# One more split step a tile, and its low halves dealt out anew between VectorE and GpSimd

## The diff under test

In 30 of the 32 tiles (the first two have a list of their own) event 4 turns from native to split, with its low half on VectorE; event 1's low half goes from GpSimd to VectorE, and event 12's from VectorE to GpSimd. The rings of high and low halves get one buffer more each, so that a tile still goes once around them. The gathers for a later block begin at event 36 of a block, where it was 30.

```diff
-TILE_EVENTS = "FVR0F0FV0HTVWFF"
+TILE_EVENTS = "FWR0W0FV0HTVVFF"
 FIRST_EVENTS = "FFR0F0FF0FKTWFF"
 FIRST_TILES = 2
...
-NSPLIT = 9
-NLOW = 8
+NSPLIT = 10
+NLOW = 9
 NPROD = 10
...
 LAY_OUT_AT = {27: (0,), 34: (1, 2)}
-GATHER_AT = {30: 0, 54: 2}
+GATHER_AT = {36: 0, 54: 2}
 GATHER_END = 30
```

## The program it belongs to

```python
e = stack([tbl_f[ids[:, f]] for f in range(39)], axis=1)          # 1024 x 39 x 16
z0 = einsum('bid,bjd->bdij', x0, x0).reshape(B, D, F0 * F0)       # layer 0
cur0 = relu(einsum('bdk,kl->bld', z0, W0))                        # 128 maps
next_h, direct0 = split(cur0, 2, axis=1)
z1 = einsum('bid,bjd->bdij', x0, next_h).reshape(B, D, F0 * Fk)   # layer 1
cur1 = relu(einsum('bdk,kl->bld', z1, W1))
z = sum(concatenate([direct0, cur1], axis=1), axis=-1)
h = relu(concatenate([z, dense_ctx], axis=1) @ W_top1 + b_top1)
y = relu(h @ W_top2 + b_top2) @ W_top3
```

## The kernel as it stood

| what | value |
|---|---|
| time, median of 3 runs | 785.91 us (778.32 to 790.67) |
| the profiled execution: time | 785.77 us |
| the profiled execution: span | 783.8 us |
| TensorE matmuls, busy | 765.1 us (98%) |
| VectorE, busy | 679.3 us (87%) |
| GpSimd, busy | 551.9 us (70%) |
| ScalarE, busy | 483.1 us (62%) |
| DMA queue that spreads the rows, share of 16 engines | 91.3% |
| granted TensorE clock, mean | 0.998 |

### Its profile

One profiled execution on the slowest core, in us unless ns is written; L12 is line 12 of the kernel. 1 busy time (PEld: TensorE's weight loads), 2 busy tenths in 40 slices (PEclk: granted clock), 3 DMA queues, 4 the chain that ended last, 5 costly groups with the idle time before them and its releaser, 6 DMA issues.

```text
span 783.8 us, 10619 instructions
## 1 busy us (share of the span) xinstructions
PE 765.1 (98%) x2938; PEld 503.8 (64%) x2938; DVE 679.3 (87%) x642; ACT 483.1 (62%) x669; POOL 551.9 (70%) x420
## 2 busy tenths in 40 slices
PE   6889999999999999999999999999999999999998
PEld 5745566676666676666666666566666667666665
DVE  7787999979898899989899787888999889998885
ACT  1555566676666567666666675557766657766642
POOL 6777478887888878787787877778787883433243
PEclk9999999999999999999999999999999999999999
DMA  8499798979999999997999899999999979899892
GB/s 279 110 244 266 221 245 235 241 195 229 254 268 232 200 243 246 248 257 198 261 226 249 197 199 217 218 230 236 230 239 248 264 206 265 221 239 248 203 257 69
DMA packets 70622, 178.96 MB, mean 228 GB/s; under 512 B 22406, under 2 KB 27482, under 8 KB 70339
## 3 DMA queue, kind: packets, MB, share of 16 engines
q1 hardware_dynamic: 61251, 176.22, 91.3%
q0 software_dynamic: 9344, 2.41, 2.6%
HBM read 175.92 MB, written 2.63 MB: 228 GB/s over the span
## 4 chain that ended last, share of the span: by engine, by line
PE 85%; DMA 5%; DVE 4%; SPq 2%; issue 1%; POOL 1%; ACT 1%; ACTq 0%; DVEq 0%; POOLq 0%
PE psum L1093 36%; PE psum L1139 13%; PE psum L1105 10%; PE psum L1146 6%; PE psum L1075 6%; PE psum L1112 5%; DMA products<-x_dram 4%; PE psum L1069 2%; PE psum L1047 2%; SPq L527 1%; PE psum L1055 1%; PE psum L1121 1%; DMA products<-small_dram 1%; DVE rows_kept L804 1%; PE psum L1128 1%
## 5 line engine op out<-in xcount | busy, mean ns | idle before, releaser
L690 DVE TENSOR_TENSOR products<-products,psum 128x1024 f32<-128x1024 f32 x320 | 382.4, 1215 | 41.4 <-DMA products<-x_dram 25.4
L581 POOL DMA_INDIRECT rows<-tbl_dram,ids_now x292 | 296.0, 1014 | 77.8 <-issue 68.4
L1093 PE MATMUL psum<-products,w 128*128 128x512 f32 x728 | 343.7, 594 | 2.4 <-DVE products L690 2.4
L590 POOL TENSOR_TENSOR zl<-products,zh 128x1024 fp32r<-128x1024 f32 x90 | 214.3, 2381 | 122.0 <-ACT zh L882 121.7
L1093 PEld LDWEIGHTS psum<-products,w 128*128 128x128 f32 x728 | 137.6, 189 | 111.6 <-issue 94.3
L876 ACT ACTIVATE zh<-psum 128x1024 fp32r<-128x1024 f32 (+1 forms) x128 | 117.3, 916 | 97.3 <-PE psum L1075 97.1
L882 ACT CAST zh<-products 128x1024 fp32r<-128x1024 f32 x122 | 124.6, 1045 | 83.7 <-DVE products L690 83.7
L698 DVE TENSOR_TENSOR zl<-psum,zh 128x1024 fp32r<-128x1024 f32 x96 | 117.0, 1219 | 14.6 <-ACT psum L877 14.3
L877 ACT ACTIVATE psum<-psum 128x1024 f32<-128x1024 f32 (+1 forms) x128 | 116.3, 908 | 0.8
L1139 PE MATMUL psum<-zh,w1h 128*128 128x512 f32 x244 | 108.3, 444 | 0.0
L1075 PE MATMUL psum<-xsel,sel 104*128 104x512 f32 (+1 forms) x224 | 98.7, 510 | 1.6 <-DVE xsel L677 0.7
(11 more groups left out here) (91 smaller groups left out, 621.0 us busy)
## 6 DMA issues: line engine op xcount, KB each, us to landing
products<-x_dram SPq DMA_DIRECT2D x320, 256.0 KB, 5.0
products<-x_dram SPq DMA_DIRECT2D x640, 128.0 KB, 5.6
rows<-tbl_dram,ids_now POOLq DMA_INDIRECT x292
x_dram<-xrows SPq DMA_DIRECT2D x31, 80.0 KB
products<-small_dram SPq DMA_DIRECT2D x1, 1600.0 KB, 7.0
w<-w_dram SPq DMA_DIRECT2D x1, 1280.0 KB, 12.8
top<-top_dram SPq DMA_DIRECT2D x2, 512.0 KB
products<-w0a_dram SPq DMA_DIRECT2D x1, 448.0 KB, 7.5
```

Source lines behind the costliest of these rows:

```text
L581: pool.indirect_dma_start(rows[:, f * DIM:(f + 1) * DIM], None, tables[f], bass.IndirectOffsetOnAxis(ap=ids_now[:, f:f + 1], axis=0)).then ...
L590: pool.tensor_tensor(zl[:, lo(e), :], products[:, prod(e), :], zh[:, half(e), :].bitcast(F32), ALU.subtract).then_inc(low_p, 1)
L690: dve.tensor_tensor(to, to, hid[:, tile % 2:tile % 2 + 1, :].to_broadcast([P, PAIR, COLS]), ALU.mult).then_inc(multiplied, 1)
L1093: ins = pe.matmul(acc[tile % 2], w1[:, c + n, :], products[:, prod(e), n * COLS:(n + 1) * COLS], start=(opens(e) and n == 0), stop=(closes ...
```

## Forecast, written ahead of the run

The prediction took TensorE, busy for 94.00 of 94.00 us in the steady stage, to bound the kernel. 785.9 us less 10.2 saved on TensorE plus 5 for stalls gave about 781 us, range 769 to 795.

## On the chip

The kernel now needs 5.9% more time.

The changed kernel takes 827.41 us (median of 4 runs, 827.36 to 829.29) against 783.62 us before (778.32 to 790.67, with one run more than in the table above): 1.059 times the time before, 95% interval 1.055 to 1.063. All ratios here are of fast runs alone, which leaves out the run of 790.67 us, over 1.5% above the fastest of its kernel. The profiled execution took 827.36 us, its span 825.6 us, at a granted clock of 1.0. By the medians of all runs it is 43.8 us slower, where about 5 us less was forecast.

What follows compares the result with a forecast made beforehand.

Steps and rivals of the forecast that it cites:

- ScalarE's extra rounding ... stay off the path: On ScalarE: the added rounding, like GpSimd's unchanged number of low halves and the later gathers, adds nothing to the time.
- The stall that was foreseen: TensorE's refill of event 3's PSUM slot, behind VectorE's low halves of events 4 and 3: gives back about 5 us.
- The strongest way to the other side: VectorE falls behind in each tile's first six events; 30 refill stalls of about 1 us, 806 us; slower by over 2%: 0.11.
- TensorE's saving: On TensorE: a split event costs 1.38 us against 1.72 native, saving 0.34 us a tile, 10.2 us in 30 tiles.
- VectorE's low half: On VectorE: one more low half a tile, 1.75 us each, 52 us in all; load in 94 us rises to 91.5.
- The gap before L704: VectorE's wait for ScalarE before L704's small subtraction, about 0.9 us a tile, takes in much of the extra low-half work.
- GpSimd and the gathers off the path: GpSimd's low halves, unchanged in number, and the later gathers stay off the path and cost nothing.

## Looking back

### Why the prediction was wrong

The forecast was 781 us, a gain of 10.2 us for TensorE less 5 us for stalls; the kernel took 827.41 us.

- **The main cause.** VectorE's low half of event 4 is queued ahead of the multiply for event 7 and the low half of event 3, and waits there for a rounding that ScalarE does only after its two squares for event 3. So the low half of event 3 is late, and with it TensorE's next fill of that PSUM slot. Two pairs of runs show it, with the same work on both sides. With event 4 split and nothing else changed the kernel took 827.66 us (1.058 of before), and 785.77 us (1.004) with only that low half issued behind the two instructions. The whole change took 827.41 us, and 792.54 us when ScalarE rounded event 4 ahead of the squares.
- **One remedy gave back only a part.** In the whole change, that low half issued behind the two instructions gave 812.45 us, 15 us less, though TensorE's wait for the low half of event 3 was gone (0.9 us). There the swap of events 1 and 12 costs some 26 to 29 us: without the swap the same kernel took 783.56 us. A block of four tiles is 5.2 us longer with it. Two copies of VectorE, which last until a low half of GpSimd ends, are 3.9 us longer in it; that they cost this much is argued, and the rest was not separated.
- **The step that failed:** "ScalarE's extra rounding ... stay off the path". It was put at nothing without a reason. ScalarE is busy for only 62% of the span, but the rounding's place in the queue put it on the path of every changed tile: the chain runs from the fill through ScalarE's squares and rounding (1.05 us) and three instructions of VectorE to the next fill.
- **The stall that was foreseen was mis-sized.** The prediction put it at the right place, the refill behind the low half of event 3, and gave it 5 us, about 0.17 us in each of 30 tiles. The trace has about 30 such waits of TensorE, 38.7 us in all by the matmuls or 52.0 by the weight loads, 1.3 to 1.7 us each. Less 10.2 us for the cheaper events, that is 28 to 42 of the 43.8 us lost. The rest was not separated; TensorE's weight loads for high halves also waited 9.6 us for the rounding, 0.3 us before. The strongest way to the other side, 1 us a tile and 806 us, had the place too, but put it down to VectorE's work.
- **TensorE's saving was sized rightly, but did not arrive.** The chain gives 1.72 us for a native event and 0.93 + 0.46 = 1.39 us for a split one. With the split alone and VectorE's order mended the time is still that of before (ratio 1.004, 0.999 to 1.009); a block of four tiles took 91.9 us there and 91.8 before, so not even the 4 x 0.34 = 1.4 us of a block show. There, too, the high half of event 4 waits for the late rounding: TensorE's weight loads lost 12.1 us in 27 such waits, about 0.45 us each, more than the 0.34 us that the event saves. It is the wait that the chain of that run passes through; that it takes the whole saving is argued from these sizes, not tested by itself.
- **VectorE's low half was overpriced.** It was priced at 1.75 us, a mean of the kernel before, and that mean holds waits for GpSimd. Of VectorE's 32 low halves in that trace, 24 began while a low half of GpSimd ran: they took 1.46 to 2.87 us and ended about 1.08 us behind it. The other 8 took 1.22 or 1.23 us. In the changed kernel none began so, all 62 took 1.20 to 1.23 us, and VectorE's busy time rose by 14.6 us (679.3 to 693.9), where 52 was forecast. That its busy time in a stretch of 94 us fell from 84.5 to 79.6 us, where 91.5 was forecast, is also due to the slower pace. Nor is it this load that costs: with the split alone, its order mended and the gathers late, VectorE was busy for 716.9 us, and the kernel took 783.56.
- **The gap before L704 was there, but held about half.** VectorE's wait before it fell from 26.6 to 9.0 us over the span. These 17.6 us are about half of what 30 low halves of event 1 take (30 x 1.22 = 36.6 us).
- **GpSimd and the gathers off the path: half right.** The gathers from event 36 cost nothing (783.56 us with the mended split, against 785.77 without). The swap costs: with event 4 native again, the swap and the later gathers took 792.27 us, 1.011 of before (1.003 to 1.019), and TensorE waited 11.6 us for GpSimd's low halves, 0.5 us before. The whole change does not show this cost (827.41 us, and 827.66 with the split alone). That it is hidden there, since TensorE's refill is later still, is argued and not tested.

### What to carry to other kernels

Before an instruction is added to an in-order queue, ask what it waits for and what stands behind it; a wait of 2 us ahead of work that is ready, in nearly every tile, costs more than the work itself, and no busy share shows it beforehand. Follow the new instruction's input back through the other engine's queue: a rounding at an engine that is 62% busy can still be late every time, because it stands behind work that waits for TensorE. When a change slows a kernel and the engines are all less busy, move one instruction in one queue before giving up the change. Here that took back the loss and showed that there was no gain to have from the split as it stands.

### What the runs showed of the hardware

A copy of 20 int32 a partition on VectorE took 0.17 us alone and 1.86 us when it began inside a subtraction of GpSimd, and ended with it, and the other copy of the block likewise (2.34 us). A subtraction on VectorE with both inputs in SBUF took 1.22 us alone; begun inside one of GpSimd, it ended about 1.08 us behind that one, so nearly all of it came after. One of these, the low half of event 12 in the kernel before:

```profile
310.28 2.40 POOL L590 TENSOR_TENSOR zl<-products,zh 128x1024 fp32r<-128x1024 f32 x1 [0.70 <-ACT zh L882]
...
311.95 1.81 DVE L712 TENSOR_TENSOR zl<-products,zh 128x1024 fp32r<-128x1024 f32 x1
```

The multiply L690, with one operand in PSUM, is not stretched: 1199 to 1231 ns in all 320 of the run with the split alone and VectorE's order mended, many of them begun inside a subtraction of GpSimd. The Trainium skill ("SBUF — State Buffer", section "Who interferes with whom") says that VectorE and GpSimd share a pair of ports; that in the modes of VectorE that use the pair, which copies can enter, the one who issues first holds it for its whole instruction; and that an operation on two tensors needs its reading side when both inputs are in SBUF. The trace agrees for the copies (1.86 and 2.34 us) and for the low half of event 12 before the change (1.81 us, against 1.22 alone).
